# Reordering the head of a transformer block: one fetch on another queue, key parts first, more warm-up products, and small moves at the end of attention

## The edit

- The weights of expert 5 are fetched from ScalarE's queue ahead of its exponentials' table, and no longer stand in SyncE's list between stacks 3 and 4. Stacks 4 to 7 and experts 6 to 9 each move one unit forward.
- Warm-up products on zeros: 22 instead of 16 in front, and 5 new ones between the projections and the first build.
- The parts of the first keys come ahead of those of the second on ScalarE and VectorE. The first stack's first keys leave PSUM on VectorE instead of ScalarE.
- The first half's rows are turned in the step before the last instead of in the last; of the last six value tiles, 1, 3, 2 are weighed ahead of the route, the first expert and the second instead of 3, 1, 2.
- The last quad's copy moves behind the third activation of the first expert, and the second half's roots behind GpSimd's rounding of piece 2 instead of piece 1.

```diff
-LAST_TILES = (3, 1, 2)
+LAST_TILES = (1, 3, 2)
...
-BEHIND_ROWS = [("stack", 2), ("stack", 3), ("expert", 5), ("stack", 4), ("stack", 5), ("stack", 6), ("stack", 7),
-               ("expert", 6), ("expert", 7), ("expert", 8), ("expert", 9)]
-
-WARM_FIRST, WARM_MAXIMA, WARM_STEP = 16, 2, 1
+FETCHED_BY_ACT = FETCHED_EARLY
+
+BEHIND_ROWS = [("stack", p) for p in range(2, PAIRS)] + [("expert", e) for e in range(6, 10)]
+
+WARM_FIRST, WARM_STACKS, WARM_MAXIMA, WARM_STEP = 22, 5, 2, 1
...
-ROOTS_AT, TURN_AT, SCORE_AT, GATES_AT = 1, 4, 5, (1, 9)
+ROOTS_AT, TURN_AT, SCORE_AT, GATES_AT = 2, 4, 5, (1, 9)
...
             part0(0)
             part0(1)
             part1(0)
+            part1(1)
             part0(2)
-            part1(1)
-            part1(2)
...
-            for n in range(BUILT * BUILDS):
+
+            keep_build(0)
+            part1(2)
+            for n in range(2, BUILT * BUILDS):
                 keep_build(n)
...
+            fetch(act, FETCHED_BY_ACT)
             A(loaded[:, 1:2], zeros[:, 0:1], ACT.Exp)
...
-                    if (n, k) == (0, 1):
+                    if (n, k) == (0, 2):
                         copy_o(QUADS - 1)
...
+            def keep_first_keys():
+                held(V.tensor_scalar(ks[:, 0, 0:HALF], build_places[1][:, :], column("fill"), 1.0, ALU.add, ALU.mult),
+                     build_full, 2).then_inc(keys_built, 1)
+
             remainder(0)
             remainder(1)
             part2(0)
+            part2(1)
             remainder(2)
-            part2(1)
+            keep_first_keys()
             part2(2)
...
+            keep_warm(WARM_STACKS, bank[1])
             for n in range(BUILDS):
                 build(n)
...
-                if s == LAST_STEP:
+                for i in range(weighed(s), weighed(s + 1)):
+                    weigh(i)
+                if s == LAST_STEP - 1:
                     pe.wait_ge(slot_read, ROWS_ITEM - SLOTS + 1)
                     turn_rows(0, slots[ROWS_ITEM % SLOTS][:, 0, :]).then_inc(s1_full, 1)
-                for i in range(weighed(s), weighed(s + 1)):
-                    weigh(i)
```

More of the change, by code:

```diff
@@ L306, in transformer_block @@
         built = sem("built")
+        keys_built = sem("keys_built")
         qk_full = sem("qk_full")
@@ L392, in load_stacks, with fetch @@
                 eng.dma_start(stacks[row:row + STACK, p, :], scr[:, head:head + DH, :]).then_inc(stack_in[p - BUILT], 16)
+        def fetch(eng, e):
+            eng.dma_start(w1_raw[:, e, :], w1[:, e, :]).then_inc(w_in[e], 16)
+            eng.dma_start(w2_raw[:, e, :, :], w2[:, e, :, :]).then_inc(w_in[e], 16)
         @block.sync
@@ L401, in _ @@
             sp.dma_start(picks_in[:, :, :, :, :], picks).then_inc(picks_here, 16)
-            def fetch(e):
-                sp.dma_start(w1_raw[:, e, :], w1[:, e, :]).then_inc(w_in[e], 16)
-                sp.dma_start(w2_raw[:, e, :, :], w2[:, e, :, :]).then_inc(w_in[e], 16)
             for e in range(FETCHED_EARLY):
-                fetch(e)
+                fetch(sp, e)
             rows = slice(BUILT * 2 * DH, P)
@@ L435, in behind_rows @@
                     else:
-                        fetch(which)
+                        fetch(sp, which)
             behind_rows(0)
@@ L1060, in values @@
                 if i == 1:
-                    pe.wait_ge(built, BUILT * BUILDS)
+                    pe.wait_ge(built, BUILT * BUILDS - 1)
                 for t in range(4):
@@ L1077, in build @@
                 elif n == 4:
-                    pe.wait_ge(built, 3)
+                    pe.wait_ge(built, 2)
                 for part in range(PARTS):
@@ L1095, in scores @@
                     if p < BUILT and tile == 0:
-                        pe.wait_ge(built, BUILDS * p + 2 + of_keys)
+                        pe.wait_ge(built, BUILDS * p + 1 + of_keys)
+                        if n == 0:
+                            pe.wait_ge(keys_built, 1)
                     elif p >= BUILT and d == 0:
@@ L1187, in _ @@
                 elif n > BUILD_BEHIND[-1]:
-                    pe.wait_ge(built, BUILDS + 1)
+                    pe.wait_ge(built, BUILDS)
                     keep_warm(WARM_MAXIMA, o_ps)
```

## The computation

```python
# x: (4, 1024, 128), 16 heads of width 8
xn = layernorm(layernorm(x)) * ln_g + ln_b          # first layer norm has no weights
q, k, v = xn @ Wq + bq, xn @ Wk + bk, xn @ Wv + bv
x = x + softmax(q k^T / sqrt(8)) v
u = layernorm(x)
shared = sum over 2 experts of gelu(rms(u) W1 + b1) W2 + b2
scores = sigmoid(u @ centroids); g, i = top_2(scores); g = g / scores.sum()
routed = sum over the 2 chosen of 8 experts of g * (gelu(rms(u) W1 + b1) W2 + b2)
return x + u + shared + routed
```

## Where the time went without the edit

| what | value |
|---|---|
| time, median of 3 runs | 179.72 us (179.47 to 180.3) |
| the profiled execution's own time | 179.47 us |
| its span, slowest core (core 7) | 177.6 us (cores: 174.8 to 177.6) |
| granted TensorE clock, cores 4 and 7 | 0.98 and 0.99, the others 1.00 |
| PE busy | 161.8 us (91%) |
| DVE busy | 149.9 us (84%) |
| ACT busy | 135.5 us (76%) |
| POOL busy | 93.1 us (52%) |
| chain that ended last, by engine | PE 52%, DVE 28%, issue 6%, DMA 5%, ACT 4% |

### One profiled run, no edit

One profiled execution on the slowest core, in us unless ns is written; L12 is line 12 of the kernel. 1 busy time (PEld: TensorE's weight loads), 2 busy tenths in 40 slices (PEclk: granted clock), 3 DMA queues, 4 the chain that ended last, 5 costly groups with the idle time before them and its releaser, 6 DMA issues.

```text
span 177.6 us, 4316 instructions; the slowest of 8 cores (174.8 to 177.6 us)
## 1 busy us (share of the span) xinstructions
PE 161.8 (91%) x1420; PEld 95.4 (54%) x1420; DVE 149.9 (84%) x290; ACT 135.5 (76%) x290; POOL 93.1 (52%) x180
## 2 busy tenths in 40 slices
PE   5874799889899999999999999987999999999992
PEld 2241243334333333333334336777998888889991
DVE  1757699999999999999997745878987996598994
ACT  3126572599999999999999996875869798967860
POOL 7539867777776776777777800112334320065430
PEclk9969999999999999999999999999999999999999
DMA  4799670234223244440000000007000005300011
GB/s 105 222 281 323 208 214 4 69 69 119 71 69 71 67 122 120 119 122 1 4 2 4 0 0 6 0 8 234 0 0 4 4 2 129 110 4 0 0 30 30
DMA packets 18077, 13.07 MB, mean 74 GB/s; under 512 B 9896, under 2 KB 14088, under 8 KB 18056
## 3 DMA queue, kind: packets, MB, share of 16 engines
q1 hardware_dynamic: 18056, 12.80, 26.2%
HBM read 10.72 MB, written 2.05 MB: 72 GB/s over the span
## 4 chain that ended last, share of the span: by engine, by line
PE 52%; DVE 28%; issue 6%; DMA 5%; ACT 4%; SPq 2%; POOL 2%; POOLq 1%; DVEq 0%; ACTq 0%
PE o_ps L1133 14%; DVE halfmax L773 14%; PE ring L1117 6%; PE slot L1101 6%; PE ring L1226 4%; PE slot L1175 3%; PE slot L1178 3%; PE slot L1177 3%; PE ring L1228 3%; PE ring L1229 3%; DVE hid_low L950 3%; DMA x_res<-x 3%; DMA stacks<-scr 2%; ACT hid L665 2%; DVE gated L973 1%
## 5 line engine op out<-in xcount | busy, mean ns | idle before, releaser
L773 DVE TENSOR_REDUCE halfmax<-slot 128x2 f32<-128x1024 f32 x64 | 73.0, 1218 | 1.6 <-PE slot L1101 1.3
L654 ACT ACTIVATE probs<-ring 128x512 f32<-128x512 f32 x128 | 68.8, 597 | 7.0 <-PE ring L1117 5.3
L950 DVE TENSOR_TENSOR hid_low<-hid,hid_high 128x256 fp32r<-128x256 f32 (+1 forms) x68 | 37.0, 570 | 6.0 <-ACT hid_high L670 5.7
L1133 PE MATMUL o_ps<-probs,vst 128*32 128x256 f32 x512 | 40.1, 390 | 0.3 <-ACT o_all L631 0.2
L665 ACT ACTIVATE hid<-slot,given 128x256 f32<-128x256 f32 (+1 forms) x68 | 32.0, 514 | 10.0 <-PE slot L1178 10.0
L1101 PE MATMUL slot<-stacks 64*128 64x512 bf16 x128 | 25.0, 387 | 2.6 <-DVE halfmax L773 1.6
L1117 PE MATMUL ring<-stacks 64*128 64x256 bf16 x256 | 25.8, 270 | 0.1
L557 POOL TENSOR_TENSOR acc<-acc,gated 128x256 f32<-128x256 f32 (+1 forms) x11 | 10.4, 945 | 26.9 <-DVE gated L973 26.9
L520 POOL TENSOR_SCALAR negmax<-halfmax 128x1 f32<-128x1 f32 x64 | 17.6, 288 | 12.6 <-DVE halfmax L773 11.6
L1226 PE MATMUL ring<-hid_high,w_high 128*128 128x256 f32 (+1 forms) x68 | 21.6, 317 | 2.1 <-DVE hid_low L950 2.1
L670 ACT CAST hid_high<-hid 128x256 fp32r<-128x256 f32 (+1 forms) x55 | 23.3, 461 | 0.0
(11 more groups left out here) (149 smaller groups left out, 224.3 us busy)
## 6 DMA issues: line engine op xcount, KB each, us to landing
w_raw<-w SPq DMA_DIRECT2D x20, 256.0 KB, 6.1
stacks<-scr SPq DMA_DIRECT2D x12, 144.0 KB
gate_in<-gates_scr SPq DMA_DIRECT2D x2, 640.0 KB, 4.8
stacks<-mparts SPq DMA_DIRECT2D x64, 0.5 KB, 2.1
picks_in<-picks SPq DMA_DIRECT2D x1, 768.0 KB, 8.9
gate_in<-gates_scr SPq DMA_DIRECT2D x2, 384.0 KB, 4.4
scr<-k_parts SPq DMA_DIRECT2D x1, 576.0 KB, 4.0
x_res<-x SPq DMA_DIRECT2D x2, 256.0 KB, 4.3
```

The lines of the kernel that those rows point to most:

```text
L654: held(A(probs[:, u % PROBS_RING, 2 * d + a, :], ring[m % 3][:, :], ACT.Exp, scale=SCALE), s2_full, m + 1).then_inc(exp_done, 1)
L773: held(V.tensor_reduce(halfmax[:, u % MAX_RING, :, tile, of_keys], slots[n % SLOTS][:, :, :], AX.X, ALU.max, negate=True), s1_full, n + 1) ...
L950: ins = V.tensor_tensor(hid_low[:, n % 2, k, 0:size], hid[:, n % 2, k, 0:size], hid_high[:, n % 2, k, 0:size].bitcast(F32), ALU.subtract). ...
L1133: last = mm(o_ps[VCOLS * h:VCOLS * (h + 1), 0:QUERIES], vst[:, c, head, :], probs[:, u % PROBS_RING, c // 2 * 2 + a, at], start=(c == 0), ...
```

## A guess before measuring

Bounds: an engine chain in the head, TensorE's program order in attention, TensorE and VectorE alternating in the FFN. Stacks minus 1.0 to 1.2, head minus 0.4, attention's end minus 0.3, copy minus 0.1: minus 1.9 us, 177.8 us, range 176.9 to 179.0.

## On the chip

New time over old: 0.9864, so faster.

The kernel after takes 177.09 us (median of 6 runs, 176.13 to 179.15) where the kernel before takes 179.42 us (6 runs, 178.33 to 180.3). The ratio is 0.9864, with a 95% interval of 0.9821 to 0.9907: 2.3 us less by the medians and 2.4 us by the ratio. The run of after at 179.15 us, in which one die was slower than the other, is left out of the ratio but not out of the median; three of its cores showed the very falls of the clock that this document is about.

A forecast was written before the change was run, and what follows sets the result against it.

The forecast's parts named there:

- The clock in the head: Head: added zeros fill TensorE's idle time, first keys' product ends about 1.3 us sooner; minus 0.4 us after eviction and waiting.
- The new copy's part of the term: Head: the reorder adds an eviction of some 0.7 us to VectorE ahead of the last part.
- The stacks: Attention: TensorE's three waits for late stacks all go, as each is asked for a unit sooner; minus 1.0 to 1.2 us.
- its strongest way to the other side: First step and head: fetch crowds rows of maxima, eviction lengthens VectorE's chain; costs about 2.5 us, 180.8 us; slower 0.06.
- The end of attention: Last shifted scores: turning rows ahead of them fills the gap, 0.72 us where products take 0.4; minus 0.3 us.
- the later copy: After attention: moving the copy later lets one activation go first; minus 0.1 us.
- the roots: Second half's roots: moving them gains nothing, as VectorE waits for the roots themselves.

## Afterwards

### Why the prediction was right

**The main cause.** The prediction said faster by 1.9 us, to 177.8 us; measured were 177.09 us and a gain of 2.3 to 2.4 us. The main cause is that TensorE's clock falls to half in the head on fewer cores; by the estimates below that is more than half of the gain. Some cores fell and some beside them did not, and the time is that of the slowest. In the profiled execution of the kernel before, the two cores that fell spanned 177.4 and 177.6 us and the six others 174.8 to 176.3 us; in that of the kernel after none fell, and the slowest spanned 175.5 us. With the added zeros (products on zeros that keep TensorE busy) taken out of the kernel after, two cores of one execution that kept the clock spanned 173.6 and 173.7 us, and two that fell twice 179.3 and 179.4 us; the slowest of these was also 1.0 us late at its first turn, the transposes of the normed rows with which TensorE's real work starts.

How often a core falls: on the chips of the experiments, 61 of 102 cores that kept more than 0.95 of the clock had fallen in the kernel before (60%), and 14 of 44 with the added zeros alone (32%). In the kernel after it was 5 of 48, but in executions taken apart, on a chip where no core showed the 0.81 of the experiments, so the step down to 10% is not shown to be the change alone. In four of the six timed executions of the kernel after no core fell, and they took 176.13 to 177.13 us; in the two where some fell it took 178.23 and 179.15 us.

The clock's share of the gain was not timed by itself, because no chip of the experiments ran at full clock. Two estimates bound it. In the profiled executions the slowest core gained 2.1 us, and 1.3 us of it is the distance from the slowest fallen core before (177.6 us) to the slowest that had not fallen (176.3 us). And undisturbed cores, those whose clock did not fall, gained 0.4 us (medians of the two profiled executions, 175.2 and 174.9 us) to 1.0 us (medians over timed executions taken apart, 175.5 and 174.5 us), which would leave 1.4 to 2.0 us of the 2.4 us to the clock.

**The clock in the head, foreseen but mis-sized.** The prediction had the head give 0.4 us: minus 1.3 us for the clock, plus 0.7 us for the new copy of the first keys on VectorE, and some waiting. The mechanism was right: on the core it read (7) TensorE fell to 0.50 at 10.6 us after standing idle ahead of its first turn, and the zeros fill that time: 1.3 to 2.3 us of idle time before, at most 0.4 us after. The size was off, because it read one core as if all were like it. On that core the first maximum came 12.4 us after the first turn, and on all cores of the kernel after 10.0 to 11.0 us after it: 1.5 to 2.4 us less where 0.4 us was forecast. On the cores that had never fallen the head got about 0.4 us longer. The new copy's part of the term held: it waited 0.33 us and took 0.75 us on VectorE ahead of the last subtraction. With the order of the parts and this copy put back the head was 9.3 to 10.0 us, but no gain was seen in the spans. A cost that the prediction left out is that the zeros can last too long: on four of the eight cores after there was no idle time left, and their first turn came at 9.3 to 9.5 us instead of 9.0 us. The Trainium skill, "TensorE: Matmul & The Clock Gate", section "What's actually happening", says that a hardware block sets the clock by how busy TensorE has been recently, and that half rate is the idle state. The traces agree in part: the ten traced cores that fell before 15 us had been idle 1.3 to 3.3 us ahead of the first turn, but in the kernel before one core fell after 1.29 us and another kept its clock after 2.29 us. Which core falls stays open.

**A second fall, not foreseen.** Core 4 before kept its clock in the projections and fell from 16.6 to 23.4 us, around the first builds. The builds are TensorE's products that lay out the first stacks; the five zeros ahead of them stand where this fall would be met. In the kernels with 16 zeros and none there, 18 of 48 traced cores fell between 15 and 27 us, with 22 and 5 none of 40. The five were not tried apart from the six in front, so which of them does it is not shown. The prediction did not price these five at all. Nor do the zeros cure every fall: with them alone, one core fell at 30.8 us during a wait of 2.34 us for rows of maxima and spanned 177.9 us, and another fell at 33.4 us.

**The stacks.** The prediction took off the whole wait for late stacks, 1.0 to 1.2 us. The wait did go, on every core, and with the fetch of expert 5 on ScalarE's queue and the stacks asked for sooner, alone, the undisturbed cores spanned 174.7 us against 175.5 us before: 0.8 us. What may account for the rest is a new wait for the rows of maxima, 0.4 to 1.5 us on six of eight cores of the kernel after. The prediction named such a wait as its strongest way to the other side, but in the first unit and from ScalarE's queue. It came mostly from the second unit on (at 35.55 and 40.83 us on core 0), and with the zeros alone and the stacks asked for as before it came on 12 of 24 cores, up to 2.3 us. What makes these rows late is open.

**The end of attention.** The prediction had minus 0.3 us for turning the rows a step sooner: from the last maximum to the first expert product it is 13.7 us instead of 14.0. It had minus 0.1 us for the later copy: 68.37 us instead of 68.45 us to the end (medians of undisturbed cores). It had nothing for the roots: VectorE still waits 1.0 us for them, as before. These small moves were read from the two profiles and not tried apart.

**Where luck helped.** The forecast came within 0.5 us although the second fall and the zeros' overrun were left out and the clock was priced from one core. The measured median also depends on how many executions have a core that falls: two of six here.

### What to carry to other kernels

Where the time is that of the slowest of several cores, read the granted clock of every core before pricing a stage on one of them: the profiled core shows what the worst case costs, not what the average does, and a change that only spares some cores a fall can be worth more than one that shortens every core. Zeros in TensorE's idle time cost 0.2 to 0.3 us here where the clock held anyway (175.7 against 175.5 us with the zeros alone, and 174.5 against 174.2 us in the kernel after, the latter in executions taken apart); cores that fell spanned 1.2 to 3.4 us more than those that did not, by the medians of each kernel. A reorder that lengthens the idle time of TensorE may need the zeros more than the order it replaces: with 16 zeros, 12 of 24 traced cores fell between 15 and 27 us in the new order and 6 of 24 in the old. Over all timed executions the share that fell was the same (57% and 60%), so this is not settled.

### What the runs showed of the hardware

Two things had not been expected. First, on the chips of the experiments the same kernel before took 192.0 to 192.5 us instead of 179.4: most cores were granted 0.81 of the clock from 14 to 16 us on, for some 160 us, while some cores beside them kept 1.00 (core 1 at 173.7 us next to core 2 at 190.9 us). The Trainium skill, "TensorE: Matmul & The Clock Gate", section "Part 1: The HAM clock gate", describes a limiter of peak current that takes a whole die to 13/16, which is 0.81; the factor agrees with the traces, the whole die does not, since cores 0 and 1 of one die and 6 and 7 of the other were never at 0.81 in that execution.

Second, VectorE's subtraction of the first keys' last part took 0.69 us on core 0 after, where it had begun ahead of GpSimd's addition, and twice that on core 1, where GpSimd had begun first. The timeline of core 0 there:

```profile
15.20 0.69 DVE L762 TENSOR_TENSOR k_parts<-rest,k_parts 128x512 bf16<-128x512 f32 x1
...
15.36 1.48 POOL L534 TENSOR_TENSOR x_res<-x_res,given 128x512 f32<-128x512 f32 x1
```

The timeline of core 1 there:

```profile
14.77 1.16 POOL L534 TENSOR_TENSOR x_res<-x_res,given 128x512 f32<-128x512 f32 x1
15.05 1.41 DVE L762 TENSOR_TENSOR k_parts<-rest,k_parts 128x512 bf16<-128x512 f32 x1
```

On core 0 it was GpSimd's addition that stretched, to 1.48 us, where it took 1.16 us on core 1. This goes far to explain what spreads the heads of after: on cores 1 and 4 the subtraction took 1.41 and 1.54 us, and they needed 10.9 and 11.0 us from first turn to first maximum; on the six others it took 0.69 us, and they needed 10.0 to 10.3 us. The Trainium skill, "GPSIMD Engine Reference", section "Specifications", says that GpSimd shares its SBUF interfaces with VectorE when the latter reads two SBUF inputs, as this subtraction does; the traces agree.
